# Query-key products stored with the channel outermost: one layout changed between GpSimd and TensorE

## The chip, the cores and the metric

The kernel runs on one core of a Trainium2 chip. The metric is the device time in microseconds (us) of one execution. TensorE multiplies matrices, VectorE, ScalarE and GpSimd work element by element on 128 partitions; in the profile they are PE (and PEld for its weight loads), DVE, ACT and POOL. SP issues DMAs.

## What is computed

The reference is one layer of a gated delta-rule attention and a mixture of experts behind it, for 8 sequences of 256 tokens and 128 features (16 heads of 8 channels). What matters here is the attention's recurrence, with a state of 8x8 for each sequence and head:

```python
Sk = jnp.einsum('bhde,bhe->bhd', Sst, k_t)
delta_gated = v_t - a_t[:, :, None] * Sk
update = b * jnp.einsum('bhd,bhe->bhde', delta_gated, k_t)
Sst = a * Sst + update
o_t = jnp.einsum('bhde,bhe->bhd', Sst, q_t)
```

Around it stand layer norms, the projections with a short convolution, normalisation of queries and keys, a group norm, a gate and an output projection, then a router that picks two of eight experts for each token, and the experts.

## The kernel before, in words

Each engine has its own instruction stream, written out by hand, and semaphores join them. Up to the experts the 128 partitions hold the 128 pairs of sequence and head. The recurrence is taken in 32 chunks of 8 tokens. Inside a chunk the tokens' influence on each other is solved beforehand; what is left from chunk to chunk is a short chain on VectorE (lines 1060 to 1100), called the scan here: four pairs of instructions for each chunk, each pair two halves of four channels. A first product of the chain, line 1090, multiplies the decayed keys `kd` (kept in `raw`) by the corrected values `u_c`: for all chunks but the first `u_c` lies in PSUM, for the first it lies in `us`, in SBUF.

The preparation runs for two halves of the sequence, `h` 0 and 1. For each half GpSimd

- fetches the gates `ab_bh` by a DMA (line 770) and forms their running products (lines 774 to 784); for the second half it then solves for a part of the first half's values (`solve_u(0)`, lines 750 to 765),
- scales the values into `us` (line 789),
- forms the products of queries and keys `qk` (lines 797 and 799): for each of the 28 pairs of a later and an earlier token of a chunk, and for the 8 tokens with themselves, for each of the 16 chunks, 8 channels; seven instructions of 896 down to 128 elements for each partition, and one of 1024. In the second half they wait until TensorE has read the first half's products, since both halves use the same place,
- forms `kd` (line 804) and scales the queries in place (line 807).

TensorE adds the products over the 8 channels (`sum_qk`, lines 1364 to 1375): for each channel one product with the identity, accumulated in PSUM, of 28*16 = 448 columns, and one of 8*16 = 128. A product in float32 is two MATMUL records in the profile, so there are 16 of 448 and 16 of 128 for each half. `sum_qk(0)` stands behind a wait for the last root of the norms (line 1415), `sum_qk(1)` behind the gate's projections (line 1425). ScalarE moves the sums to `aq_low` and `aq_diag` (line 502). GpSimd then solves `solve_u(1)` and goes into its last loop of the attention (lines 821 to 835): for 8 blocks of 32 tokens it forms 16 slots of products each (`out_product`, lines 102, 109, 118), which TensorE adds (line 1452). A block waits for its last chunk's state. In the last block VectorE forms ten of the slots and adds them in pairs (TensorE takes the pairs in line 1456).

In the same stretch VectorE prepares the second half: the norms (lines 996 to 999), the keys' products and their sum (1017, 1023), `gc_neg` (line 1025, a tensor_scalar from SBUF to SBUF), then seven steps of a solve (1040, 1045), and then begins the scan.

Of the kernel before, what the change touches and what calls it, by code (L numbers as in the profile page):

```python
# [15 lines left out]
C = 8  # L16
NH = 2
SH = S // NH
CH = SH // C
# [9 lines left out]
NLOW = C * (C - 1) // 2  # L29
# [121 lines left out]
def build(nc, x, Wq, bq, Wk, bk, Wv, bv, q_conv, k_conv, v_conv, Wa, ba, Wb, bb, Wg, bg,  # L151
          gn_scale, gn_bias, Wo, bo, norm_w, router_t, gu_t, down_t, res_alpha, conv_rows, head_mask, batch_mask, out):
    ctx = ExitStack()
    with ctx:
        def sb(name, shape):
            return ctx.enter_context(nc.sbuf_tensor(name, shape, F32))
# [51 lines left out]
        slots_buf = sb("slots_buf", [P, 8192])  # L208
# [54 lines left out]
        QK = (NLOW + C) * CH * D  # L263
# [3 lines left out]
        TMP = (C - 1) * CH * D  # L267
        w_tmp, u_tmp = ring[:, 0:TMP], ring[:, TMP:2 * TMP]
        u_tmp_pool = slots_buf[:, QK + 2 * D * SH:QK + 2 * D * SH + (C - 1) * max(NU) * D]
        qk = slots_buf[:, 0:QK].rearrange("p (m c e) -> p m c e", m=NLOW + C, c=CH)  # L270
        og = qs[:, :, :, :, :].rearrange("p a w j t -> p (a w j t)")[:, 0:S * D].rearrange(
            "p (n d t) -> p n d t", n=NB, d=D)
        sq_dump = xn[:, :, :, :].rearrange("p a j t -> p a (j t)")
# [1341 lines left out]
```

How the kernel before makes its waits and increments, by code:

```python
    def link(self, ins):  # L84
        self.step(ins)
        self.eng.wait_ge(self.sem, self.n)
# [1 line left out]
    def wait(self):  # L89
        self.eng.wait_ge(self.sem, self.n)
# [292 lines left out]
        @block.sync  # L383
# [16 lines left out]
            sp.dma_start(w_o[:, :], Wo).then_inc(w_in, 16)  # L400
            sp.dma_start(normw_sb[:, :], col(norm_w)).then_inc(w_in, 16)
            sp.dma_start(w_router[:, :], router_t).then_inc(w_in, 16)
            sp.dma_start(bo_row[:, :], bo.unsqueeze(0)).then_inc(w_in, 16)
            sp.dma_start(alpha_sb[:, :], res_alpha.partition_broadcast(P)).then_inc(w_in, 16)
            sp.dma_start(h_mask[:, :], head_mask).then_inc(row_in, 16)
            sp.dma_start(b_mask[:, :], batch_mask).then_inc(row_in, 16)
            for g, w in CONVOLVED:
                h, b0 = group(g)
                sp.wait_ge(silu_ready, nth_convolved((g, w)))
                sp.dma_start(qkv_d[h, w, b0:b0 + TG].rearrange("b p t -> p b t"), qs[:, g % 2, w, :, :]
                             ).then_inc(conv_out[h, w], 16)
                if g % 2:
                    sp.wait_ge(conv_out[h, w], 2 * 16)
                    sp.dma_start(raw[:, h, w, :, :], qkv_d[h, w].rearrange("b (h d) t -> (b h) d t", h=H)
                                 ).then_inc(raw_in[h, w], 16)
            def back(n):
                sp.wait_ge(og_out[n], 16)
                sp.dma_start(gT[:, n], o_d[n].rearrange("b p t -> p b t")).then_inc(gT_in, 16)
# [72 lines left out]
            def tails(h):  # L493
                act.wait_ge(decay_ready, h + 1)
                if h:
```

## Time and profile before

| what | value |
|---|---|
| median of 3 runs | 376.43 us (376.42 to 377.17) |
| the profiled execution's own time | 378.57 us |
| its span in the profile | 376.6 us |
| mean granted TensorE clock | 0.848 of full speed |
| busy, share of the span | PE 74%, DVE 72%, POOL 69%, ACT 44% |
| idle time of PE before line 1373, one wait for POOL, one for ACT | 7.1 us, 3.4 us |
| idle time of POOL before line 797, for PE | 4.7 us |

An engine's busy share says how much of the span its instructions took, not whether anybody waited for them; for that there are the chain of waits, which is followed back from the last instruction, and the timeline of one engine, in which the idle time ahead of an instruction and what ended it stand in brackets.

### The profile page before, as it was taken

The page shows a single profiled execution, that of the slowest core. Times are in us where ns is not written, and L with a number is a line of the kernel's source. Part 1 is how long each engine was busy: PE and PEld are TensorE (multiplying, and loading weights), DVE is VectorE, ACT ScalarE, POOL GpSimd, SP SyncE. Part 2 cuts the span into 40 slices and gives each one's busy share as a digit, 9 for nine tenths or more (in the row PEclk, how much of TensorE's full clock was granted, in tenths as well). Part 3 has the DMA queues.
Part 4 walks back from the last instruction along what each step waited for, and adds up shares of the span by engine and source line. Part 5 has one row for each costly group of instructions (what it writes and reads, how often), then busy time and mean ns, then how long its engine had stood idle before and what let it go on. Part 6 is the DMA issues. An engine that isn't in the chain of part 4 may idle for free.

```text
span 376.6 us, 5325 instructions
## 1 busy us (share of the span) xinstructions
PE 280.3 (74%) x1373; PEld 195.6 (52%) x1373; DVE 271.4 (72%) x780; ACT 167.3 (44%) x382; POOL 258.5 (69%) x344
## 2 busy tenths in 40 slices
PE   6999997893893999898981565249999998986000
PEld 5444344250342655654651452249999988875000
DVE  4757989999999999999659938924444444444591
ACT  1388787205222333323144222027677665643342
POOL 1423596949999999998306794266777777776281
PEclk9999999898596999899668556559999999999555
DMA  7244524100000001011296210011111112121602
GB/s 215 54 139 141 138 84 140 59 0 0 1 0 0 15 16 28 2 29 30 56 324 192 63 50 0 0 35 49 55 49 54 50 49 54 51 49 56 223 28 84
DMA packets 34549, 25.03 MB, mean 66 GB/s; under 512 B 12737, under 2 KB 32194, under 8 KB 34402
## 3 DMA queue, kind: packets, MB, share of 16 engines
q1 hardware_dynamic: 30290, 19.17, 17.0%
q0 software_dynamic: 2592, 5.38, 5.1%
q10 hardware_dynamic: 1648, 0.27, 0.5%
q8 instruction: 7, 0.11, 0.1%
q14 instruction: 12, 0.10, 0.1%
HBM read 15.70 MB, written 9.11 MB: 66 GB/s over the span
## 4 chain that ended last, share of the span: by engine, by line
DVE 41%; POOL 12%; PE 10%; issue 8%; DMA 7%; ACT 3%; ACTq 0%; DVEq 0%; POOLq 0%; SPq 0%
DVE banks L1099 7%; DVE banks L1081 7%; POOL expert_rows L876 7%; POOL us L868 5%; PE banks L1537 5%; DMA expert_rows<-wx,dest 4%; DVE outer L1090 4%; DVE ring L1067 3%; DVE stats L905 3%; DVE kn L1331 2%; PE banks L1547 2%; DVE banks L1045 1%; DVE ring L1040 1%; PE banks L1497 1%; DVE slots_buf L1240 1%
## 5 line engine op out<-in xcount | busy, mean ns | idle before, releaser
L1452 PE MATMUL banks<-slots_buf,ident 128*128 128x256 f32 (+3 forms) x236 | 59.4, 396 | 10.7 <-POOL slots_buf L102 10.6
L1537 PE MATMUL banks<-states 128*128 128x128 f32 (+1 forms) x468 | 61.7, 283 | 0.0
L1537 PEld LDWEIGHTS banks<-states 128*128 128x128 f32 (+1 forms) x468 | 56.4, 189 | 0.6 <-DVE slots_buf L1279 0.2
L1452 PEld LDWEIGHTS banks<-slots_buf,ident 128*128 128x128 f32 x236 | 38.6, 203 | 31.8 <-POOL slots_buf L102 13.6
L1279 DVE TENSOR_TENSOR slots_buf<-slots_buf,banks 128x384 f32<-128x384 f32 x39 | 21.6, 555 | 43.7 <-ACT slots_buf L659 43.7
L868 POOL DMA_INDIRECT us<-expert_inputs,src x39 | 37.8, 968 | 19.7 <-issue 11.3
L876 POOL DMA_INDIRECT expert_rows<-wx,dest x39 | 38.4, 985 | 13.4 <-issue 9.8
L1410 PE MATMUL banks<-x_pad,w_tap 128*128 128x512 f32 x96 | 42.8, 595 | 0.7 <-ACT x_pad L513 0.7
L1373 PE MATMUL banks<-slots_buf,ident 128*128 128x448 f32 (+1 forms) x64 | 33.8, 702 | 10.5 <-POOL slots_buf L799 7.1
L102 POOL TENSOR_TENSOR slots_buf<-states,qn 128x256 f32<-128x256 f32 x59 | 37.6, 680 | 1.4 <-DVE us L1081 1.3
L647 ACT COPY states<-raw 128x704 f32 x39 | 30.0, 771 | 16.4 <-issue 16.3
L601 ACT ACTIVATE outer<-banks,gc 128x64 f32<-128x64 f32 x30 | 11.3, 377 | 56.8 <-DVE ring L1067 56.7
L659 ACT ACTIVATE slots_buf<-banks 128x384 f32<-128x384 f32 x39 | 19.1, 490 | 36.4 <-PE banks L1537 36.4
L1547 PE MATMUL banks<-wx,slots_buf 128*128 128x128 f32 (+1 forms) x234 | 32.6, 275 | 0.5 <-issue 0.5
L1373 PEld LDWEIGHTS banks<-slots_buf,ident 128*128 128x128 f32 x64 | 14.4, 228 | 30.0 <-issue 17.9
L1410 PEld LDWEIGHTS banks<-x_pad,w_tap 128*128 128x128 f32 x96 | 17.5, 188 | 23.2 <-issue 21.2
L1547 PEld LDWEIGHTS banks<-wx,slots_buf 128*128 128x128 f32 (+1 forms) x234 | 29.2, 191 | 0.7 <-issue 0.7
L720 POOL TENSOR_TENSOR rstd<-mv,mhalf 128x4 f32<-128x4 f32 x12 | 13.2, 1097 | 23.0 <-DVE mv L915 22.8
L1099 DVE TENSOR_REDUCE banks<-outer 128x32 f32<-128x288 f32 (+1 forms) x62 | 26.1, 482 | 0.0
L1081 DVE TENSOR_REDUCE banks<-ring 128x32 f32<-128x288 f32 x60 | 25.3, 483 | 0.0
L1067 DVE TENSOR_TENSOR ring<-wx,banks 128x256 f32<-128x256 f32 x62 | 23.9, 444 | 0.0
L1090 DVE TENSOR_TENSOR outer<-raw,banks 128x256 f32<-128x256 f32 x60 | 23.2, 443 | 0.0
(223 smaller groups left out, 557.9 us busy)
## 6 DMA issues: line engine op xcount, KB each, us to landing
qkv_scratch<-qs SPq DMA_DIRECT2D x12, 256.0 KB, 2.2
raw<-qkv_scratch SPq DMA_DIRECT2D x6, 512.0 KB, 3.4
raw<-_ffn_gate_up_weight_dram SPq DMA_DIRECT2D x1, 2816.0 KB, 10.3
x_all<-in_L_attn_x_dram SPq DMA_DIRECT2D x4, 256.0 KB, 4.9
o_scratch<-qs SPq DMA_DIRECT2D x8, 128.0 KB, 1.7
slots_buf<-o_scratch SPq DMA_DIRECT2D x8, 128.0 KB, 2.5
ring<-n_L_ffn_down_weight_dram SPq DMA_DIRECT2D x2, 512.0 KB, 11.7
expert_inputs<-qs SPq DMA_DIRECT2D x4, 256.0 KB, 2.2
```

Of the source, the lines that this page charges most:

```text
L102: eng.tensor_tensor(slots[:, s].rearrange("p (c r) d -> p c r d", r=C), states[:, c0:c1, s * D:(s + 1) * D].unsqueeze(2).broadcast_to([P, ...
L868: gp.indirect_dma_start(out=xg[:, j % RG, :], out_offset=None, in_=nm_d, in_offset=bass.IndirectOffsetOnAxis(ap=src[:, j:j + 1], axis=0)). ...
L876: gp.indirect_dma_start(out=y_d, out_offset=bass.IndirectOffsetOnAxis(ap=dest[:, i:i + 1], axis=0), in_=y_sb[:, i % RY, :], in_offset=None ...
L1067: v.tensor_tensor(ws[:, c % (2 * RING), :, rows, 0:D], wx[:, tok, :].unsqueeze(2).broadcast_to([P, C, DL, D]), state_psum(c).rearrange("p ...
L1081: v.tensor_reduce(dst, ws[:, c % (2 * RING), :, rows, :], AX.X, ALU.add).then_inc(scan, 1)
L1090: v.tensor_tensor(outer[:, c % 2, a * DL * D:(a + 1) * DL * D, 0:C].rearrange("p (d e) i -> p d e i", d=DL), kd[c // CH][:, c % CH].unsque ...
L1099: v.tensor_reduce(state_psum(c + 1)[:, half], outer[:, c % 2, half, 0:C + (c > 0)], AX.X, ALU.add).then_inc(scan, 1)
L1373: ins = mm(banks[:, bank, 0:(m1 - m0) * CH], ident[:, :], qk[:, m0:m1, :, e], start=(e == 0), stop=(e == D - 1))
L1410: ins = mm(banks[:, bank_of(g, w), :], w_tap[:, w, k, :], x_pad[:, b0:b0 + TG, k + h * SH:k + (h + 1) * SH], start=(k == 0), stop=(k == KW ...
L1452: mm(output_rows(n, s), ident[:, :], slot_rows(slots, s, first_row(s)), start=(s == 0), stop=(not last_block and s == SLOTS - 1)).then_inc ...
L1537: ins = mm(banks[0:m, bank, q * P:(q + 1) * P], gu_cur[:, k, at + h0:at + h0 + m], rhs, start=True, stop=True)
L1547: ins = mm(banks[:, 5 + k, 0:P], hidden[0:m, k, q * P:(q + 1) * P], down_cur[0:m, k, q, :], start=(q == 0), stop=(q == 2))
```

## The change

The products `qk` lay with the 8 channels of a pair side by side; now the channel is the outermost index, and for one channel all pairs and chunks lie side by side:

```diff
-        qk = slots_buf[:, 0:QK].rearrange("p (m c e) -> p m c e", m=NLOW + C, c=CH)
+        qk = slots_buf[:, 0:QK].rearrange("p (e m c) -> p m c e", m=NLOW + C, c=CH)
```

`QK` is 36*16*8 = 4608 elements in both. The instructions that use `qk` are the same and stand in the same order. GpSimd's writes in lines 797 and 799 had their elements side by side, in the order in which they are formed; now each of 8 consecutive elements goes 576 elements (2304 bytes) behind the one ahead of it. TensorE's reads in line 1373 took every eighth element; now they take 448 or 128 that lie side by side. No wait, no other instruction and no other place in memory changes.

## Rows read from the trace of the kernel before

**Rows 1.** Page, its head and the chain that ended last, by engine.

```profile
span 376.6 us, 5325 instructions
...
DVE 41%; POOL 12%; PE 10%; issue 8%; DMA 7%; ACT 3%; ACTq 0%; DVEq 0%; POOLq 0%; SPq 0%
```

**Rows 2.** That chain in order of time: start us, us, what.

```profile
78.80 0.86 DVE gc_neg L1025
...
91.70 1.95 DVE outer L1090 x2
...
178.61 1.96 POOL slots_buf L102 x3
...
182.96 4.01 PE banks L1456 x10
```

**Rows 3.** Timeline of PE: start us, us, instructions [idle before <-releaser].

```profile
67.23 16.85 PE L1373 MATMUL banks<-slots_buf,ident 128*128 128x448 f32 x32 [3.39 <-ACT rn L478]
83.90 1.90 PE L1425 MATMUL banks<-x_pad,w_proj 128*128 128x512 f32 x4
...
182.77 4.19 PE L1456 MATMUL banks<-slots_buf,ident 128*128 128x256 f32 x10
```

**Rows 4.** Windows on PE: stretch, its length, PE busy (instructions), PEclk, DMA share, GB/s.

```profile
68.00:70.00 2.00, 2.00 (x4) 0.50 0.52 180
...
72.00:74.00 2.00, 2.00 (x4) 1.00 0.00 0
...
184.00:186.00 2.00, 2.00 (x6) 0.50 0.00 0
```

**Rows 5.** Timeline of POOL, both halves' preparation, and the last block of slots.

```profile
41.89 2.38 POOL L789 TENSOR_TENSOR us<-raw,ab_bh 128x1024 f32<-128x1024 f32 x1 [8.90 <-DMA raw<-qkv_scratch]
44.22 8.63 POOL L797 TENSOR_TENSOR slots_buf<-qn,kn 128x896 f32<-128x896 f32 x7
52.81 2.37 POOL L799 TENSOR_TENSOR slots_buf<-qn,kn 128x1024 f32<-128x1024 f32 x1
55.31 2.06 POOL L804 TENSOR_TENSOR raw<-kn,tail 128x1024 f32<-128x1024 f32 x1
57.23 1.96 POOL L807 TENSOR_TENSOR qn<-qn,gc 128x1024 f32<-128x1024 f32 x1
...
77.18 2.38 POOL L789 TENSOR_TENSOR us<-raw,ab_bh 128x1024 f32<-128x1024 f32 x1
84.22 8.96 POOL L797 TENSOR_TENSOR slots_buf<-qn,kn 128x896 f32<-128x896 f32 x7 [4.67 <-PE banks L1373]
...
178.28 2.28 POOL L102 TENSOR_TENSOR slots_buf<-states,qn 128x256 f32<-128x256 f32 x3 [1.31 <-DVE us L1081]
```

**Rows 6.** Timeline of POOL and DVE, instruction by instruction, at the scan's start.

```profile
91.66 0.73 POOL L797 TENSOR_TENSOR slots_buf<-qn,kn 128x256 f32<-128x256 f32 x1
...
91.70 1.16 DVE L1090 TENSOR_TENSOR outer<-raw,us 128x256 f32<-128x256 f32 x1
...
92.33 0.85 POOL L797 TENSOR_TENSOR slots_buf<-qn,kn 128x128 f32<-128x128 f32 x1
...
92.78 0.87 DVE L1090 TENSOR_TENSOR outer<-raw,us 128x256 f32<-128x256 f32 x1
```

**Rows 7.** Page, costliest groups: line 1090 in all other chunks (busy us, mean ns).

```profile
L1090 DVE TENSOR_TENSOR outer<-raw,banks 128x256 f32<-128x256 f32 x60 | 23.2, 443 | 0.0
```

**Rows 8.** Timeline of DVE: line 1025 in the first and the second half.

```profile
46.19 0.22 DVE L1025 TENSOR_SCALAR gc_neg<-gc 128x128 f32<-128x128 f32 x1
...
78.70 0.94 DVE L1025 TENSOR_SCALAR gc_neg<-gc 128x128 f32<-128x128 f32 x1
```

**Rows 9.** Timeline of ACT: 1024 elements read side by side, and read 512 bytes apart.

```profile
51.63 1.05 ACT L467 ACTIVATE slots_buf<-raw 128x1024 f32<-128x1024 f32 x1
52.57 2.01 ACT L469 COPY kn<-raw 128x1024 f32<-128x1024 f32 x1
```

## The prediction

> **What bounds the kernel now.** I read the chain of waits first. VectorE holds the largest share of it, 41% of a span of 376.6 us [rows 1], and in order of time it runs on VectorE from the second half's preparation through the scan, until the last block's slots take over at 178.61 us [rows 2]. In that stretch what VectorE does later ends the kernel later, one for one. Then I read the timelines of TensorE and GpSimd for the two places that the layout touches. TensorE's first sum of query-key products starts at 67.23 us, when ScalarE's root lets it, and takes 16.85 us; GpSimd's second set of products waits 4.67 us for it [rows 3, 5]. It looks like a bottleneck, but neither engine is on the chain there: GpSimd's lead is used up only at the last block, where it waits 1.31 us for the scan [rows 5]. Last I read VectorE and GpSimd side by side, instruction by instruction, and there they meet. The first chunk's line 1090 has both operands in SBUF. Its halves took 1.16 and 0.87 us [rows 6], against 443 ns in the other chunks, where one operand is in PSUM [rows 7]. The first half was released when GpSimd's instruction ended (91.66 + 0.73 = 92.39, and 0.44 behind that is 92.83 of 92.86); GpSimd's next one, issued at 92.33, then ran until 93.18, and the second half ended 0.47 behind that [rows 6]. So the two engines take turns, a whole instruction each. Line 1025 shows the same: 0.22 us in the first half, 0.94 in the second, where it ends at 79.64, just behind GpSimd's line 789 at 77.18 + 2.38 = 79.56 [rows 5, 8].
>
> **The change, step by step.**
>
> *TensorE's reads.* With every eighth element read, 16.85 us for 16*448 + 16*128 = 9216 columns is 1.83 ns a column. It was no faster at the full clock: the granted clock was 0.50 at 68 to 70 us and 1.00 from 72, with as many matmuls in a stretch of two microseconds [rows 4]. Columns side by side: 1.90/4 = 0.475 us for 512, or 0.93 ns a column, at full clock [rows 3]; at half clock (0.50 in 184 to 186 us) line 1456 took 4.19 us for 2*1152 columns, 1.82 ns [rows 3, 4]. So the strided read costs what half the clock costs, and the new layout helps only where the clock is full. With half clock for the first 4 us, as before, these do 2190 columns, and the other 7026 take 6.5 us: the sum ends at 67.23 + 4 + 6.5 = 77.7 us instead of 84.08, 6.4 us earlier. The second sum likewise shrinks by 5 to 6 us; nobody on the chain waits for it.
>
> *GpSimd's arrival.* With TensorE done at 77.7, its second set starts behind its own line 789, which takes 2.33 us to the next start (41.89 to 44.22): at 77.18 + 2.33 = 79.51, 4.7 us earlier than 84.22 [rows 5]. That lead is worth nothing at the end, because the scan releases the last block (the 1.31 us wait becomes about 5.9). But it moves what VectorE meets at 91.70. In the first half the set takes 44.22 to 52.81 = 8.59 us, line 799 to line 804 another 2.50. So line 804 starts at 79.51 + 8.59 + 2.50 = 90.60 and holds until 92.66, across the moment at which VectorE issues line 1090. The first half of it goes then, to 93.10; GpSimd's line 807, already issued, takes its turn of 1.96 us, to 95.06; the second half ends at 95.50. Before, it ended at 92.78 + 0.87 = 93.65 [rows 6]. **Cost: 1.85 us on the chain.** Everything in the scan behind it moves by that.
>
> *Line 1025.* It waits for line 789 as before. Where both want to go on at 79.5, GpSimd is held for at most the 0.22 us that line 1025 took in the first half [rows 8]; I put 0.1 us on the second set, and so on line 804's end.
>
> *GpSimd's strided writes.* The trace has none 2304 bytes apart. Nearest rows: line 789 writes every eighth float (32 bytes) and takes 2.38 us for 1024 elements, line 799 writes side by side and takes 2.37, both with two operands that change with each element; line 804 writes 32 bytes apart, 2.06, against 1.96 of line 807 [rows 5]. That is 0 to 5%, or 0 to 0.55 us on the 11.0 us of one half. The far bound is another engine: ScalarE reads 512 bytes apart in 2.01 us what takes 1.05 side by side [rows 9], twice as long, or 11 us a half. I exclude a gain: the writes have no row in which a stride is cheaper. I take 0.05 us a half, as lines 797 and 799 read like line 789. In the first half it delays line 789 of the second half, and with it line 1025; in the second half it delays line 804's end. Together 0.1 us.
>
> *Later.* What line 1025 and TensorE's tail do: the last block starts when the scan ends, and TensorE then needs 4.01 us for the pairs at half clock [rows 2, 4]. If the moved work left it at full clock there, 2 us of that would be gone; if the clock fell a little sooner, up to 0.3 us would be added. I take zero.
>
> Sum: 1.85 + 0.1 + 0.1 = 2.05 us, on the profiled execution's 378.57 us 0.54%. That execution stood 0.6% above the median of the runs, 376.43; 0.54% on the median gives **378.5 us**. About 0.2%, 0.75 us, is what a measurement of this kernel can tell from no change.
>
> **The rivals.**
>
> *Nothing moves (10%).* If contiguous reads don't speed TensorE up, or the clock stays at half during the first sum, it ends at 84.08 as now, GpSimd starts as now, and the time is 376.4. The equal rate at both clocks speaks against it.
>
> *VectorE slips through (10%), the other side.* If the strided writes stretch GpSimd's sets by about a fifth, 2.3 us a half, line 789 of the second half starts at 79.5, behind line 1025's issue at 78.70, which then keeps the 0.72 us that it now waits; and at 91.0 VectorE again meets the short products at the end of the set (they run from 90.8 to 92.2), as it does now. Then 376.4 - 0.7 = 375.7. It decides from 1.5 us a half on; rows 5 show a fifth of that at most.
>
> *GpSimd becomes the bound (8%).* Its lead is 4.67 + 1.31 = 5.98 us, so beyond 3.0 us a half the last block waits for GpSimd instead of the scan. At half as much again, 5.5 us a half, 11.0 - 5.98 = 5.0, or 381.4. The Trainium skill, "GPSIMD Engine Reference", section "Performance pitfalls for Q7 kernels", gives half as much again for reads with a step over 8 bytes; if it held for writes, this would be the case. Lines 789 and 804, which write 32 bytes apart, show nothing like it.
>
> *TensorE's tail gives it back (10%).* The turns are lost as forecast, but the full clock in the last block returns up to 2 us: 376.5 to 377.5.
>
> **How the numbers follow.** The forecast has 62%, and spans 377.3 (GpSimd gives way within line 807) to 379.6 (0.55 us a half: 1.1 - 0.1 more). The range 376.1 to 379.7 takes in the forecast, the unmoved case and most of the tail's, and leaves out the slipping through and GpSimd as the bound. Slower by over 0.2%: 62 + 8 and a tenth of the tail's, 0.70; within: the unmoved, the rest of the tail's and a part of the slipping through, 0.22; faster: 0.08.
>
> **What would show it.** Line 1373's matmuls: about 0.41 us for 448 columns at full clock and a first sum that ends near 77.7. Line 797 of the second half at 79.5 to 79.7 with no wait for TensorE. The first chunk's line 1090 at 91.7 with about 1.4 and 2.4 us for its halves, beside lines 804 and 807. GpSimd's wait before the last block grown to 5 to 8 us. The forecast is wrong if the two halves of line 1090 together stay near 2 us, if lines 797 and 799 together take over 12 us a half, or if the wait for TensorE ahead of line 797 is still there.

## The result, and the profile after

The changed kernel took 378.24 us (median of 8 runs, 377.40 to 380.45), the kernel before 376.43 (8 runs, 375.69 to 377.39): a ratio of 1.0049, 95% interval 1.0025 to 1.0072. It is slower by 1.8 us, with 0.9 to 2.7 in the interval. The prediction was 378.5 us.

The two profiled executions do not show this in their ends. The one after took 377.58 us, with a span of 375.8, and the one before 378.57, with 376.6. Where the profile gains and loses has to be read stage by stage.

First what the change does to the two engines that it names. TensorE's two sums, on the timeline of PE after (start us, us, instructions, and in brackets the idle time ahead and what ended it):

```profile
67.48 8.06 PE L1373 MATMUL banks<-slots_buf,ident 128*128 128x448 f32 x32 [3.40 <-ACT rn L478]
...
90.38 10.98 PE L1373 MATMUL banks<-slots_buf,ident 128*128 128x448 f32 x32 [10.06 <-POOL slots_buf L799]
```

The first took 16.85 us before [rows 3]. GpSimd's preparation, on the timeline of POOL after:

```profile
44.17 8.70 POOL L797 TENSOR_TENSOR slots_buf<-qn,kn 128x896 f32<-128x896 f32 x7
52.81 2.40 POOL L799 TENSOR_TENSOR slots_buf<-qn,kn 128x1024 f32<-128x1024 f32 x1
...
79.42 8.62 POOL L797 TENSOR_TENSOR slots_buf<-qn,kn 128x896 f32<-128x896 f32 x7
87.98 2.35 POOL L799 TENSOR_TENSOR slots_buf<-qn,kn 128x1024 f32<-128x1024 f32 x1
90.46 2.06 POOL L804 TENSOR_TENSOR raw<-kn,tail 128x1024 f32<-128x1024 f32 x1
92.38 2.35 POOL L807 TENSOR_TENSOR qn<-qn,gc 128x1024 f32<-128x1024 f32 x1
```

The writes 2304 bytes apart cost almost what the writes side by side did: 8.70 and 2.40 us against 8.63 and 2.37 in the first half [rows 5], and 8.62 and 2.35 in the second, as in run 1 below, whose writes lie side by side. The second set starts at 79.42 with no wait, 4.8 us earlier. And line 804 now lies across 91.6 us, where VectorE issues the first chunk's pair. The timeline of DVE after, instruction by instruction:

```profile
74.82 3.88 DVE L1023 TENSOR_REDUCE banks<-ring 128x448 f32<-128x3584 f32 x1
78.62 0.93 DVE L1025 TENSOR_SCALAR gc_neg<-gc 128x128 f32<-128x128 f32 x1
79.58 1.23 DVE L1027 TENSOR_TENSOR banks<-banks,gc_neg 128x1024 f32<-128x1024 f32 x1
...
91.61 1.28 DVE L1090 TENSOR_TENSOR outer<-raw,us 128x256 f32<-128x256 f32 x1
...
92.82 2.38 DVE L1090 TENSOR_TENSOR outer<-raw,us 128x256 f32<-128x256 f32 x1
```

The first half ends at 92.89, 0.37 us behind line 804 (90.46 + 2.06 = 92.52). The second ends at 95.20, 0.47 behind line 807 (92.38 + 2.35 = 94.73), which in turn took 2.35 us instead of 1.96, as it was held by the first. The pair took 3.58 us instead of 1.95 [rows 2, 6].

The scan's last sum, in the chain of waits before and after (start us, us, what); the first row is of before:

```profile
178.20 0.38 DVE us L1081
```

```profile
179.74 0.38 DVE us L1081
```

It ends at 178.58 before and at 180.12 after: 1.54 us later. The pair began 0.09 us earlier and took 1.63 us longer, so what it lost went through the scan undiminished. Then the profile loses the trace of it. ScalarE begins to collect the last block's sums at the same time in both, on the timeline of ACT, before and then after:

```profile
187.00 0.38 ACT L580 ACTIVATE qs<-banks 128x256 f32<-128x256 f32 x1 [7.32 <-PE banks L1456]
```

```profile
186.98 0.38 ACT L580 ACTIVATE qs<-banks 128x256 f32<-128x256 f32 x1 [5.76 <-PE banks L1456]
```

From the scan's end to there it is 8.42 us before and 6.86 after. The engine between is TensorE, and the windows on PE after (stretch, its length, busy, PEclk, DMA share, GB/s) have the reason:

```profile
182.00:184.00 2.00, 2.00 (x8) 0.50 0.91 178
184.00:186.00 2.00, 2.00 (x9) 0.74 0.00 0
186.00:188.00 2.00, 2.00 (x8) 1.00 0.00 0
```

Before, 184 to 186 us ran at half clock [rows 4] and the pairs' ten matmuls took 4.19 us [rows 3]; after, 2.63. So these two executions differ by 1.5 us there, in the opposite direction. The medians say that this isn't the rule; the experiments look at it.

### The profile page after: what moved, and what is told of

The parts are those of the page before. It is cut to its first block, busy times and chain, and to the rows that moved or that the text cites. A ratio compares the mean times of both kernels' runs of the same rounds, so it can differ in the third digit from the quotient of the medians.

```text
span 375.8 us, 5325 instructions
## 1 busy us (share of the span) xinstructions
PE 265.2 (71%) x1373; PEld 194.4 (52%) x1373; DVE 274.9 (73%) x780; ACT 167.3 (45%) x382; POOL 258.5 (69%) x344
## 4 chain that ended last, share of the span: by engine, by line
DVE 41%; POOL 12%; PE 11%; issue 9%; DMA 6%; ACT 2%; ACTq 0%; DVEq 0%; POOLq 0%; SPq 0%
POOL expert_rows L876 7%; DVE banks L1099 7%; DVE banks L1081 6%; POOL us L868 5%; PE banks L1537 5%; DVE outer L1090 4%; DVE ring L1067 3%; DMA expert_rows<-wx,dest 3%; DVE stats L905 3%; PE banks L1547 2%; DVE kn L1331 2%; DVE banks L1045 1%; DVE ring L1040 1%; PE banks L1497 1%; DVE slots_buf L1240 1%
## 5 line engine op out<-in xcount | busy, mean ns | idle before, releaser
L1452 PE MATMUL banks<-slots_buf,ident 128*128 128x256 f32 (+3 forms) x236 | 60.6, 411 | 22.6 <-POOL slots_buf L102 22.5
L1537 PE MATMUL banks<-states 128*128 128x128 f32 (+1 forms) x468 | 60.7, 280 | 0.0
L1537 PEld LDWEIGHTS banks<-states 128*128 128x128 f32 (+1 forms) x468 | 55.4, 186 | 0.7 <-DVE slots_buf L1279 0.2
L1373 PE MATMUL banks<-slots_buf,ident 128*128 128x448 f32 (+1 forms) x64 | 19.0, 461 | 13.5 <-POOL slots_buf L799 10.1
L1099 DVE TENSOR_REDUCE banks<-outer 128x32 f32<-128x288 f32 (+1 forms) x62 | 24.8, 440 | 0.0
L1081 DVE TENSOR_REDUCE banks<-ring 128x32 f32<-128x288 f32 x60 | 24.1, 441 | 0.0
L1067 DVE TENSOR_TENSOR ring<-wx,banks 128x256 f32<-128x256 f32 x62 | 22.7, 401 | 0.0
L1090 DVE TENSOR_TENSOR outer<-raw,banks 128x256 f32<-128x256 f32 x60 | 21.9, 401 | 0.0
```

Of the source, the lines that this page charges most:

```text
L1067: v.tensor_tensor(ws[:, c % (2 * RING), :, rows, 0:D], wx[:, tok, :].unsqueeze(2).broadcast_to([P, C, DL, D]), state_psum(c).rearrange("p ...
L1081: v.tensor_reduce(dst, ws[:, c % (2 * RING), :, rows, :], AX.X, ALU.add).then_inc(scan, 1)
L1090: v.tensor_tensor(outer[:, c % 2, a * DL * D:(a + 1) * DL * D, 0:C].rearrange("p (d e) i -> p d e i", d=DL), kd[c // CH][:, c % CH].unsque ...
L1099: v.tensor_reduce(state_psum(c + 1)[:, half], outer[:, c % 2, half, 0:C + (c > 0)], AX.X, ALU.add).then_inc(scan, 1)
L1452: mm(output_rows(n, s), ident[:, :], slot_rows(slots, s, first_row(s)), start=(s == 0), stop=(not last_block and s == SLOTS - 1)).then_inc ...
L1537: ins = mm(banks[0:m, bank, q * P:(q + 1) * P], gu_cur[:, k, at + h0:at + h0 + m], rhs, start=True, stop=True)
```

## The experiments

**The theories.** A: the loss is turns. GpSimd comes earlier, its long line 804 meets the two products of the first chunk, both of whose operands lie in SBUF, and the engines take turns. B: the layout itself costs, by strided writes or by TensorE's shorter work and its clock. C: the first chunk's pair is slow by itself. D: TensorE's clock in the last block hides or gives back part of what the scan does. Each run is compared with the kernel before in the same session: 376.67 us (32 runs) for the first four, 376.62 (29) for the next four, 377.0 (17) for the last two.

**1. Early without the layout.** The layout of before; the second half's low products lie in a free part of `slots_buf`, the diagonal ones in `qs`, so that the wait for TensorE's first sum falls away. GpSimd waits for its own `solve_u(0)` instead, whose scratch space lies where the low products now go, and its scratch for `solve_u(1)` moves to `qs` (these lines, and those that use the new names, are left out here).

```diff
-        qk = slots_buf[:, 0:QK].rearrange("p (m c e) -> p m c e", m=NLOW + C, c=CH)
+        qk_low = [b.rearrange("p (m c e) -> p m c e", m=NLOW, c=CH) for b in (slots_buf[:, 0:LOWS], slots_buf[:, QK:QK + LOWS])]
+        qk_diag = [b.rearrange("p (m c e) -> p m c e", m=C, c=CH) for b in (slots_buf[:, LOWS:QK], qs_flat[:, 0:QK - LOWS])]
...
                 if h:
-                    pool.wait_ge(qk_psum, h)
+                    pool.wait_ge(u_pool, 1)
```

> The layout of before, but the second half's products lie in places of their own, so that GpSimd doesn't wait for TensorE and comes as early as in the change (line 797 near 79.5 us) while TensorE still reads every eighth element. Theory A (turns: line 804 meets the first chunk's two products on VectorE): the pair takes about 3.5 us instead of 1.95, and the time is 378.0 to 378.4, as with the change. Theory B (the layout itself costs: strided writes, or TensorE's shorter work and its clock): the time stays at 376.4.

It took 378.89 us, ratio 1.0062 (1.0038 to 1.0086). Its timelines of PE, POOL and DVE (lines are four higher):

```profile
67.00 16.95 PE L1377 MATMUL banks<-slots_buf,ident 128*128 128x448 f32 x32 [3.39 <-ACT rn L482]
...
77.49 2.38 POOL L793 TENSOR_TENSOR us<-raw,ab_bh 128x1024 f32<-128x1024 f32 x1
...
78.08 1.87 DVE L1029 TENSOR_SCALAR gc_neg<-gc 128x128 f32<-128x128 f32 x1
...
90.86 2.05 POOL L808 TENSOR_TENSOR raw<-kn,tail 128x1024 f32<-128x1024 f32 x1
...
92.02 3.60 DVE L1094 TENSOR_TENSOR outer<-raw,us 128x256 f32<-128x256 f32 x2
```

TensorE reads every eighth element as slowly as before, the products are written side by side, and the loss is there, with the pair at 3.60 us. The early GpSimd is enough; B is not needed. It is 0.5 us more than A named at most, and the rows have a place for that: line 1025's counterpart (here 1029) was issued earlier in line 789's turn (here 793) than before, and so waited longer for its end, 77.49 + 2.38 = 79.87: 1.87 us instead of 0.94.

**2. The layout without the early start.** The change, with GpSimd's second set held until a step of VectorE's solve.

```diff
                 if h:
                     pool.wait_ge(qk_psum, h)
+                    pool.wait_ge(vec, 80)
```

> The change, but GpSimd's second set of products also waits for a step of VectorE's second solve, which ends near 84.6 us, so that it starts 0.4 us later than before the change and 5.2 later than with it. Theory A: GpSimd is again in its short products when VectorE issues the first chunk's pair, the pair takes 1.9 to 2.2 us, and the time is 376.3 to 376.7. Theory B: it stays near 378.2.

```profile
84.14 9.38 POOL L798 TENSOR_TENSOR slots_buf<-qn,kn 128x896 f32<-128x896 f32 x7 [5.28 <-DVE ring L1041]
...
91.01 2.19 DVE L1091 TENSOR_TENSOR outer<-raw,us 128x256 f32<-128x256 f32 x2
```

The pair is back at 2.19 us (timelines of POOL and DVE above), as A said. The time doesn't decide: 377.71 us lies between the 376.7 that A named at most and the 378.2 of B, the ratio of 1.0018 (0.9997 to 1.0040) is no clear difference from before, and the runs spread from 375.97 to 379.12. The profiled execution is the fastest of them. Whether a part of the layout's cost is left here stays open; runs 5 and 7 bear on it.

**3. The turn given to VectorE.** The change, and one wait more: GpSimd holds line 804 until the pair is formed.

```diff
+                if h:
+                    pool.wait_ge(scan, 2)
                 pool.wait_ge(tail_ready, (C - 1) * (h + 1))
```

> The change, and GpSimd waits ahead of line 804 of the second half until VectorE has formed the first chunk's two products (a semaphore that counts them already). Theory A: the pair takes 0.74 us as in the other chunks, 2.8 us less than with the change and 1.2 less than before, and the time is 375.2; GpSimd comes some 2 us later, which its idle time ahead of the last blocks takes up. Theory B: 378.2 or more, since GpSimd only gets later.

```profile
91.23 0.62 DVE L1092 TENSOR_TENSOR outer<-raw,us 128x256 f32<-128x256 f32 x1
...
91.77 0.61 DVE L1092 TENSOR_TENSOR outer<-raw,us 128x256 f32<-128x256 f32 x1
...
92.46 2.06 POOL L806 TENSOR_TENSOR raw<-kn,tail 128x1024 f32<-128x1024 f32 x1 [2.52 <-DVE outer L1092]
```

With GpSimd standing still (timelines of DVE and POOL above), the two halves take 0.62 and 0.61 us, 1.15 together: less than a third of 3.58, but more than the 0.74 that I took from the other chunks [rows 7]. The 0.2 us more for each half don't come from two operands in SBUF as such: in the last block of the same run VectorE adds two operands of the same size, both in SBUF, in 0.41 us, with GpSimd idle beside it (timelines of DVE and POOL):

```profile
182.01 0.41 DVE L1121 TENSOR_TENSOR slots_buf<-slots_buf 128x256 f32<-128x256 f32 x1
...
187.33 0.59 POOL L839 TENSOR_TENSOR gn_s<-gn_s,mhalf 128x1 f32<-128x1 f32 x1 [6.76 <-DVE gn_s L1130]
```

Those lie side by side, while line 1090 reads `us` with 32 bytes from element to element; whether that is the reason was not tried. The time was 376.32, ratio 0.9991 (0.9974 to 1.0009): the change's loss is gone, and the gain over before that A named is not shown.

**4. The values in PSUM, with the old layout.**

```diff
+            act.wait_ge(u_home, 1)
+            act.wait_ge(aq_moved, 2)
+            nc.scalar.copy(u_psum(0), us[:, 0:C, :].rearrange("p r d -> p d r")).then_inc(u_first, 1)
             act.wait_ge(decay_ready, NH)
             fetch_w(1)
...
-                u_c = u_psum(c) if c else us[:, tok, :].rearrange("p r d -> p d r")
+                u_c = u_psum(c)
+                if c == 0:
+                    dve.wait_ge(u_first, 1)
```

> The layout of before; ScalarE copies the first chunk's values into PSUM ahead of the scan, so that the first chunk's pair has one operand in SBUF as in all other chunks. Theory A: the pair takes 0.74 us instead of 1.95 and the time is 375.2. A rival to the cause of the wait (C: line 1090 of the first chunk is slow by itself, as the first of its line, or by its operands' layout): 376.4.

```profile
91.18 0.75 DVE L1096 TENSOR_TENSOR outer<-raw,banks 128x256 f32<-128x256 f32 x2
```

On the timeline of DVE the pair takes 0.75 us beside a GpSimd at the same products, so the wait goes with the place of `u_c`. The copy also puts the values side by side, so run 4 alone doesn't tell the place from the stride; but the same operands took 1.15 us in run 3, so C, slow by itself, holds for 0.4 us of the pair at most. The time was 376.55, ratio 0.9999 (0.9976 to 1.0021), so 1.2 us of gain in the scan's first pair did not come out at the end. In its profile the scan behind the pair took 85.62 us (91.93 to 177.55) against 84.93 before (93.65 to 178.58), which is 0.7 us of it. ScalarE's last collection starts at 184.43, but the rest of the span took 189.7 us, against 188.4 to 189.2 in the runs below; over all profiles this rest varies from 188.4 to 189.7. The two longest are of the old layout (the kernel before and run 4), the others of both layouts overlap. What takes the time there was not tried.

**5 to 7. The same with TensorE kept at work ahead of the last block.** In run 3's profile the way behind the scan took 8.3 us, as in that of the kernel before. In run 4's it was 177.55 to 184.43, 6.9 us (the expectation on record has 7.3, misread). To take that difference away, four products that nobody reads:

```diff
+                if last_block:
+                    pe.wait_ge(og_sum, 3)
+                    pe.wait_ge(og_sq, 3)
+                    for k in range(4):
+                        mm(banks[:, 3, 0:2 * P], ident[:, :], ident[:, :].unsqueeze(1).broadcast_to([P, 2, P]),
+                           start=True, stop=True)
```

> The layout of before; ahead of the last block TensorE forms four products of the identity with itself into a bank that is free by then (1.9 us of work that nobody reads), so that it isn't idle there. In the profiles so far the way from the scan's end to the end of the last block's sums took 8.4 us (before), 6.9 (the change), 8.3 (the change with the turn given) and 7.3 (old layout, values in PSUM), by the granted clock in it. Theory D (part of what the scan gains or loses is given or taken back there by TensorE's clock, as it happens to fall): with the extra work that way takes 6.8 to 7.3 us and the time is 375.0 to 376.0. Against it: the clock falls all the same, and the time is 376.4 to 376.9.

> The change with the same extra products. Theory A (turns): 1.6 us above the old layout with them, and the pair at 3.58 us. Theory D says the tail is then the same in both. If the change's loss comes from elsewhere, the difference is another.

> The change, with the wait ahead of line 804 that lets VectorE's first pair go, and the extra products. Theory A with D: 1.2 us below the old layout with the extra products, 2.8 below the change with them. If the gain of the turn is lost somewhere else than in the tail's clock, it is less than 0.5 below.

The windows on PE and the timeline of ACT with the old layout and the products:

```profile
182.00:184.00 2.00, 1.76 (x8) 1.00 0.20 32
184.00:186.00 2.00, 1.99 (x7) 1.00 0.00 0
...
185.66 0.38 ACT L580 ACTIVATE qs<-banks 128x256 f32<-128x256 f32 x1 [5.77 <-PE banks L1462]
```

The clock stays full. From the scan's end (177.98 + 0.80 = 178.78) it is 6.88 us to ScalarE's 185.66, and 6.9 in the two others as well. D is right about the tail. It is not right about the median of the old layout: 376.50 us, ratio 0.9994 (0.9980 to 1.0007), where D named 375.0 to 376.0, and only the spread shrank (375.87 to 377.21, against 375.73 to 378.53 of before in the same session). Most runs of the kernel before thus seem to have the short tail already, though only one of them was profiled; of the profiles of this study only its own and run 3's have the long one, and run 1's lies between (7.15). With the products the three stand apart:

| run | median us | ratio to before | the pair on VectorE, us |
|---|---|---|---|
| 5: old layout | 376.50 | 0.9994 (0.9980 to 1.0007) | 2.25 |
| 6: the change | 377.57 | 1.0028 (1.0013 to 1.0044) | 3.58 |
| 7: the change, turn given | 375.50 | 0.9971 (0.9958 to 0.9984) | 1.16 |

```profile
91.58 2.25 DVE L1090 TENSOR_TENSOR outer<-raw,us 128x256 f32<-128x256 f32 x2
```

```profile
91.12 3.58 DVE L1090 TENSOR_TENSOR outer<-raw,us 128x256 f32<-128x256 f32 x2
```

```profile
91.40 1.16 DVE L1092 TENSOR_TENSOR outer<-raw,us 128x256 f32<-128x256 f32 x2
```

The pairs (timelines of DVE, runs 5, 6 and 7) differ by 1.33 and by 2.42 us, the medians by 1.07 and by 2.07. A's 1.6 above the old layout and 1.2 below it were 1.07 and 1.00, in part because the old layout's own pair varies too (1.95 in one profile, 2.25 in another). Runs 5 and 7 differ by 1.00 us and their pairs by 1.09: about 0.1 us is left for what else the layout may cost (B), and that is less than these medians can tell.

**8. Both waits of VectorE taken away.** The change, run 4's copy, the extra products, and line 1025 moved to ScalarE.

```diff
-                own.step(v.tensor_scalar(gc_neg[:, :, :], gc[:, :, c0:c1], -1.0, None, ALU.mult))
                 own.wait()
+                dve.wait_ge(neg_ready, h + 1)
...
+                nc.scalar.activation(gc_neg[:, :, :], gc[:, :, h * CH:(h + 1) * CH], ACT.Copy, scale=-1.0).then_inc(neg_ready, 1)
```

> The change, the first chunk's values copied to PSUM by ScalarE, line 1025 (the negated gates) also moved to ScalarE, and the extra products. Theory A: the pair takes 0.74 us, and the 0.94 us that line 1025 takes on VectorE, 0.72 of it behind GpSimd's line 789, are gone: the scan ends 2.1 us earlier than with the old layout, and the time is 2.0 to 2.2 below the old layout with the extra products.

```profile
74.39 3.89 DVE L1037 TENSOR_REDUCE banks<-ring 128x448 f32<-128x3584 f32 x1
78.37 1.23 DVE L1041 TENSOR_TENSOR banks<-banks,gc_neg 128x1024 f32<-128x1024 f32 x1
...
90.40 0.75 DVE L1106 TENSOR_TENSOR outer<-raw,banks 128x256 f32<-128x256 f32 x2
...
183.40 0.38 ACT L594 ACTIVATE qs<-banks 128x256 f32<-128x256 f32 x1 [5.76 <-PE banks L1478]
```

374.57 us (6 runs), ratio 0.9946 (0.9928 to 0.9965), 1.9 below run 5, where 2.0 to 2.2 were expected. The timelines of DVE and ACT show both parts: line 1027's counterpart (here 1041) begins 0.09 us behind the end of the sum of line 1023 (74.39 + 3.89 = 78.28), where after the change it began 0.88 behind it (74.82 + 3.88 = 78.70, and 79.58), and the pair takes 0.75.

**9 and 10. What is left of the layout then.** The same edits on the old layout, beside a repeat of run 8.

> The layout of before with everything of the best version: the first chunk's values in PSUM, the negated gates on ScalarE, the extra products of TensorE. Theory A says that the layout works on the time only through the turns of GpSimd and VectorE; where none of the pair and of line 1025 is left, the two layouts take the same time within 0.5 us. A rival (E: an earlier GpSimd or a shorter TensorE helps by itself, hidden so far): the old layout is slower by 1 us or more.

> The best version so far once more, on the same chip as the old layout with the same edits: 374.4 to 374.8.

376.21 us (12 runs; ratio 0.9969, 0.9949 to 0.9988) and 375.54 (6 runs; 0.9958, 0.9942 to 0.9975). The repeat missed its 374.4 to 374.8 by 0.7 us. The intervals overlap; the medians lie 0.67 us apart, between the two theories, and this is hardly clear of the spread: three of run 9's twelve times lie below the highest of run 10. The two profiles show a difference in the scan, but they are no measure of the medians, as run 10's profiled execution, 374.62, was the fastest of its six by 0.9 us. The scan's end lies 1.82 us apart in them, 178.38 and 176.56; 0.63 of that is there when the pair begins (91.05 and 90.42), and 1.2 arises at chunk 13: from its line 1090 to that of the next chunk it is 4.22 us in run 9 and 3.02 in run 10. Timelines of ACT and DVE, and a window on PE, of the old layout with the edits:

```profile
127.83 0.38 ACT L594 ACTIVATE qs<-banks 128x256 f32<-128x256 f32 x1 [3.54 <-PE banks L1474]
...
128.97 0.82 DVE L1115 TENSOR_REDUCE banks<-outer 128x32 f32<-128x288 f32 x2 [1.11 <-ACT outer L615]
...
124.00:126.00 2.00, 2.00 (x8) 0.75 0.00 0
```

At chunk 12 ScalarE's in-order queue has the first block's collection ahead of the scan's own copies. With GpSimd and TensorE late, it waits 3.54 us there, and the scan, now ahead by 2 us, waits 1.11 us for ScalarE; the granted clock was still 0.75 in 124 to 126 us. In the kernel before, the same collection waited 1.25 us and the scan not at all:

```profile
127.19 0.38 ACT L580 ACTIVATE qs<-banks 128x256 f32<-128x256 f32 x1 [1.25 <-PE banks L1452]
```

With the new layout GpSimd's 4.8 us of lead take this wait away; the timeline of ACT in run 10 has no idle time ahead of the collection:

```profile
123.53 0.41 ACT L594 ACTIVATE qs<-banks 128x256 f32<-128x256 f32 x1
```

So in the profiles the layout spares the scan this wait, but only when VectorE's turns are no longer in the way; that it is what parts the medians is not shown. In run 4 the same wait was 2.57 us and held the scan by 0.15, and in run 2 it was 2.5 without holding it in the profiled execution; whether it held the scan in the other executions of those runs was not tried.

## Why the prediction was right

*TensorE's reads.* Forecast: the first sum ends at 77.7. It ended at 75.54 (67.48 + 8.06), 0.87 ns a column. The read rate was a little better than the 0.93 forecast. The reading that strided columns run at the rate of half clock held: in the five profiles with the old layout the sum took 16.85 to 16.97 us, however long the half clock lasted. The half clock of the first 4 us, which I carried over, did not come in this profile; where it came with the new layout (runs 2, 8 and 10), the sum took 9.59, 9.76 and 11.09 us. It changed nothing, as GpSimd was the later one in every case.

*GpSimd's arrival.* 79.51 forecast, 79.42 measured; line 804 at 90.60 and at 90.46. Of the strided cost, put at 0.05 us a half, the first half shows 0.10 (8.70 + 2.40 against 8.63 + 2.37) and the second nothing, and it reached neither line 789 nor the pair. The hold by line 1025 is not seen (8.62 us for the set).

*The pair.* Forecast 1.4 and 2.4 us with an end at 95.50; measured 1.28 and 2.38 with an end at 95.20. The term was 1.85 us for the pair's end and came out at 1.55 (93.65 to 95.20). The scan's end moved by 1.54, the median by 1.81; the sum had 2.05, with 0.2 us of small terms that were nothing. So the mechanism and the size were right, but that the median came within 0.3 us of the forecast is partly luck: its interval reaches from 0.9 to 2.7 us, and with the last block kept at full clock the same change cost 1.07 (runs 5 and 6).

*The last blocks.* I had GpSimd's wait grow at the last block alone. It grew in three places, with 7.6 us in all, and the last of them is 2.61, not the 5 to 8 that I named; on the timeline of POOL after:

```profile
157.94 5.05 POOL L102 TENSOR_TENSOR slots_buf<-states,qn 128x256 f32<-128x256 f32 x8 [2.14 <-ACT states L605]
...
168.99 5.05 POOL L102 TENSOR_TENSOR slots_buf<-states,qn 128x256 f32<-128x256 f32 x8 [2.83 <-ACT states L605]
...
179.83 2.28 POOL L102 TENSOR_TENSOR slots_buf<-states,qn 128x256 f32<-128x256 f32 x3 [2.61 <-DVE us L1081]
```

*The rivals.* The one in which nothing moves fell with the first sum's 8.06 us; the two that needed expensive strided writes fell with 8.70 and 2.40. The tail's clock was real, and of the size named (1.5 us of up to 2), but it does not follow the layout: the way behind the scan was long before (8.42) and with the change in run 3 (8.3), and short after (6.86) and with the old layout in run 4 (6.9). That it differs between executions of one kernel is likely and not shown, as one execution of each was profiled.

*Small figures.* The shares of "slower" (62, 8 and a tenth of 10) add up to 0.71, not 0.70; 1.0 us above 378.5 is 379.5, not 379.6; and 0.55 us is over a third of 1.5, not a fifth. None of them changes the forecast.

*What was missed.* "That lead is worth nothing at the end" holds for the kernel as it was. The profiles of runs 9 and 10 show that it spares the scan 1.1 us once this is 2 us faster, through ScalarE's queue at chunk 12, a place that I hadn't looked at; in the medians that gain is hardly clear of the spread.

## What to carry to other kernels

A wait taken from an engine off the chain doesn't only save nothing; it moves that engine's instructions in time, and what they then meet on a shared resource can sit on the chain. So look at which long instruction will stand beside those of the engine on the chain that have been seen to wait for it (here VectorE's products with both operands in SBUF, and line 1025, from SBUF to SBUF), and keep the longer one back by a wait where there is room: one wait of GpSimd took back here what the layout had cost (run 3, and run 7 against run 6). And when a stage gets faster, look through in-order queues for a side job that now comes too early.

## What the runs showed that was not expected

The first chunk's products are slower than the others even beside an idle GpSimd: 0.62 us for 128x256 against 443 ns with the values in PSUM (run 3, rows 7). As two operands in SBUF took 0.41 us elsewhere in the same run, the place alone is not the reason.

The half clock at the start of TensorE's first sum was there in the profile of before (0.50 at 68 to 70 us, rows 4) and not in that of after (1.00 in the same stretch), with the same work on TensorE ahead of it and the same 3.4 us of idle time. Of all profiles, the five with the old layout have it, and of the seven with the new one three (runs 2, 8 and 10). Such stretches, at the last block too, may be behind a part of the spread of nearly 3 us over the executions of the kernel before (375.73 to 378.53 in one session). That is not shown: with the extra products, which keep the last block at full clock, the spread was 1.3, 2.0 and 2.3 us in runs 5, 6 and 7.

The profiles also differ ahead of everything studied here: VectorE begins the sum of line 1023 in the second half between 74.27 and 75.05 us, without a link to the layout. So ends of two profiles can't be compared without taking off where they began.
